# Fifteen of sixteen x2 row blocks transposed by DMA instead of TensorE in an attention and feed-forward layer

**Profile.** One profiled execution on the slowest core, in us unless ns is written; L12 is line 12 of the kernel. 1 busy time (PEld: TensorE's weight loads), 2 busy tenths in 40 slices (PEclk: granted clock), 3 DMA queues, 4 the chain that ended last, 5 costly groups with the idle time before them and its releaser, 6 DMA issues.

```text
span 2788.3 us, 33873 instructions; the slowest of 8 cores (2779.4 to 2788.3 us)
## 1 busy us (share of the span) xinstructions
PE 2744.0 (98%) x13048; PEld 1258.8 (45%) x13048; DVE 1546.5 (55%) x1760; ACT 846.0 (30%) x762; POOL 364.8 (13%) x290
## 2 busy tenths in 40 slices
PE   8999999999999999999999999999999999999998
PEld 4544444444444444444444444444444444444443
DVE  1321123339997866758777777777733661226614
ACT  0464545640001112234555555555510000200002
POOL 2000000000000001320000000000000480003900
PEclk9999999999999999999999999999999999999999
DMA  9999999978989987984666677666687894657953
GB/s 162 294 332 292 302 267 233 300 218 206 217 244 246 251 239 200 273 248 154 203 203 204 208 215 215 212 200 199 207 274 238 270 315 182 245 208 266 300 196 136
DMA packets 226559, 653.58 MB, mean 234 GB/s; under 512 B 12128, under 2 KB 155744, under 8 KB 174688
## 3 DMA queue, kind: packets, MB, share of 16 engines
q1 hardware_dynamic: 126144, 452.78, 49.5%
q0 software_dynamic: 34592, 118.54, 18.8%
q10 hardware_dynamic: 65664, 80.09, 10.7%
HBM read 563.31 MB, written 138.41 MB: 252 GB/s over the span
## 4 chain that ended last, share of the span: by engine, by line
PE 94%; DMA 3%; DVE 2%; issue 1%; SPq 0%; DVEq 0%; ACT 0%; POOL 0%; ACTq 0%; POOLq 0%
PE ps L740 27%; PE ps L852 14%; PE ps L815 11%; PE ps L639 8%; PE ps L701 8%; PE ps L671 8%; PE ps L659 8%; PE ps L727 5%; PE ps L571 4%; DMA w_c<-stg 2%; DMA xa<-x_ck 1%; DMA ha<-h_c 1%; SPq L517 0%; PE ps L712 0%; DVE hs L1211 0%
## 5 line engine op out<-in xcount | busy, mean ns | idle before, releaser
L815 PE MATMUL ps<-wb,ha 128*128 128x512 fp8e4 x1536 | 332.0, 379 | 0.0
L1403 ACT ACTIVATE sb<-sb 128x2048 f32<-128x2048 f32 x128 | 244.0, 1907 | 185.4 <-DMA sb<-w_t 185.4
L740 PE MATMUL ps<-xt,pq 128*128 128x512 bf16 x1024 | 231.8, 379 | 3.7 <-DVE ub L1130 1.7
L852 PE MATMUL ps<-wb,ha 128*128 128x512 fp8e4 x1024 | 227.5, 382 | 6.0 <-DVE rw L1337 6.0
L740 PE MATMUL ps<-x,pq 128*128 128x512 bf16 x1024 | 231.6, 379 | 1.4 <-ACT x L1435 1.4
L740 PE MATMUL ps<-xt,pqs 128*128 128x512 bf16 x1024 | 231.6, 379 | 1.2 <-DVE xt L1067 0.7
L815 PEld LDWEIGHTS ps<-wb,ha 128*128 128x128 bf16 x1536 | 150.3, 98 | 181.2
L727 PE MATMUL ps<-mm,xf 128*128 128x512 bf16 x1024 | 223.6, 379 | 3.5 <-DVE xz L1081 3.5
L1530 ACT ACTIVATE sqd<-rw 128x2048 bf16<-128x2048 f32 x15 | 28.7, 1910 | 639.6 <-DVE rw L1326 618.8
L639 PE MATMUL ps<-wr,gg 128*128 128x512 bf16 x1024 | 221.3, 379 | 0.8 <-DVE gg L919 0.8
L659 PE MATMUL ps<-tt,wr 128*128 128x512 bf16 x1024 | 221.2, 379 | 0.0
(11 more groups left out here) (140 smaller groups left out, 3212.3 us busy)
## 6 DMA issues: line engine op xcount, KB each, us to landing
sb<-w_t SPq DMA_DIRECT2D x128, 1024.0 KB, 11.0
qs<-w_t SPq DMA_DIRECT2D x128, 1024.0 KB, 9.0
ha<-h_c SPq DMA_DIRECT2D x28, 2048.0 KB, 13.1
wb<-w_c SPq DMA_DIRECT2D x48, 1024.0 KB, 7.3
h_c<-hst ACTq DMA_DIRECT2D x32, 1024.0 KB, 7.6
wb<-w_l SPq DMA_DIRECT2D x32, 1024.0 KB, 10.3
h_c<-hss ACTq DMA_DIRECT2D x32, 768.0 KB, 11.9
w_c<-stg SPq DMA_DIRECT2D x27, 896.0 KB, 19.7
```

Source lines behind the costliest of these rows:

```text
L740: m = t.matmul(bank(h_bank[name] + c), w1_op(g, name, k), x2_op(name, k, c), start=(opens and k == 0), stop=(k == 7), skip_group_check=not ...
L815: mmi = t.matmul(bank(2 * i + c), h[:, o:o + P], w[:, k * H + c * 512:k * H + c * 512 + 512], start=(kg == 0 and k == 0), stop=(kg == 3 an ...
L852: m = t.matmul(bank(b + j), a[:, o + k * step + j * P:o + k * step + j * P + P], w[:, k * 512:k * 512 + 512], start=(opens and k == 0), st ...
L1403: a.activation(sb[i % 4][:], sb[i % 4][:], AF.Abs, accum_out=sacc[:, i:i + 1]).then_inc(a_st, 1)
```

**Old kernel.**

| | before |
|---|---|
| median of 3 runs | 2791.03 us |
| the profiled execution's own time | 2789.86 us |
| its span, slowest core | 2788.3 us |
| spans of the eight cores | 2779.4 to 2788.3 us |
| granted clock of TensorE, lowest and highest core | 0.997, 0.999 of full |
| TensorE busy | 2744.0 us, 98% |
| VectorE busy | 1546.5 us, 55% |
| ScalarE busy | 846.0 us, 30% |
| DMA, mean over the span | 234 GB/s |

**Reference program.**

```python
q, k, v = x @ Wq, x @ Wk, x @ Wv                    # [S, E], S = E = 2048
scores = q.T @ k / sqrt(64)                         # [E, E], over the sequence
attn = (softmax(scores, -1) @ v.T).T @ Wo
x = layernorm(x + attn)                             # x2 below
w1_q, w2_q = absmean_quant(w1), absmean_quant(w2)   # values -1, 0, 1
h = gelu(x @ w1_q.T + b1)                           # 8192 wide
y = layernorm(x + h @ w2_q.T + b2)
```

**Patch.** SyncE issues two DMA transposes per row block, each of 128 x 1024 bf16 from xb straight into x2, for s = 0 to 14. TensorE's transposes and ScalarE's copy stay for s = 15 alone. Who waited for t_xt or a_xc (the reuse of xb, the first products, `x2_sums`) waits for the DMA's semaphores d_xt, one for each xb buffer. In SyncE's order a block's transposes stand behind the load of a w2 block and ahead of `xres(s + 3)`.

```diff
--- before.py
+++ after.py
@@ -72,6 +72,7 @@
         d_st = sems("d_st", 4)
         d_xr = sems("d_xr", 3)
         d_x2 = sems("d_x2", 3)
+        d_xt = sems("d_xt", 2)
         d_q = sems("d_q", 5)
         d_ws = sems("d_ws", 3)
         d_hs = sems("d_hs", 2)
@@ -449,6 +450,14 @@
                 def xres(s):
                     sy.dma_start(out=xz[s % 3][:], in_=rows(x_tm, s)).then_inc(d_xr[s % 3], 16)
 
+                def x2_turn(s):
+
+                    sy.wait_ge(v_xb, s + 1)
+                    for a in range(2):
+                        sy.dma_start_transpose(
+                            out=bass.AP(x2, a * 16384 + s % 2 * 8192 + s // 2 * P, [[32768, P], [H, 8], [1, P]]),
+                            in_=xb[s % 2][:, a * H:a * H + H]).then_inc(d_xt[s % 2], 16)
+
                 def qload(q):
                     if q < NQ:
                         which, j = qseq[q]
@@ -489,6 +498,8 @@
                         qload(y_tile(s) + 2)
                     if 13 <= s < 15:
                         qload(64 + s - 11)
+                    if s < NB - 1:
+                        x2_turn(s)
                     if s + 3 < NB:
                         sy.wait_ge(d_x2[s % 3], 16 * (s // 3 + 1))
                         xres(s + 3)
@@ -706,8 +717,6 @@
 
                 def x2_transposes(s):
                     t.wait_ge(v_xb, s + 1)
-                    if s >= 1:
-                        t.wait_ge(a_xc, s)
                     for d in range(NB):
                         m = t.transpose(tbank(6 + d // 8)[:, (d % 8) * P:(d % 8) * P + P],
                                         xb[s % 2][:, d * P:d * P + P], ident[:])
@@ -730,8 +739,6 @@
                     m.then_inc(t_y, 1)
                     if n == 3:
                         t.wait_ge(a_m, 64)
-                    if jc == 3 and s >= 1:
-                        x2_transposes(s - 1)
 
 
                 def product(g, name, c):
@@ -746,12 +753,14 @@
                 t.wait_ge(v_s, s_cnt(0, "P7"))
 
                 t.wait_ge(v_y, 61)
-                t.wait_ge(a_xc, 8)
+                for b in range(2):
+                    t.wait_ge(d_xt[b], 32 * 4)
                 product(0, "P1", 0)
                 t.wait_ge(v_xt, x_cnt(0, 0))
                 product(0, "P5", 0)
                 t.wait_ge(v_y, 62)
-                t.wait_ge(a_xc, 15)
+                t.wait_ge(d_xt[0], 32 * 8)
+                t.wait_ge(d_xt[1], 32 * 7)
                 product(0, "P1", 1)
                 x2_transposes(NB - 1)
                 t.wait_ge(v_y, 64)
@@ -759,7 +768,7 @@
                 product(0, "P6", 0)
                 t.wait_ge(a_c, 1)
                 product(0, "P2", 0)
-                t.wait_ge(a_xc, 16)
+                t.wait_ge(a_xc, 1)
                 product(0, "P2", 1)
                 t.wait_ge(v_xt, x_cnt(0, 1))
                 product(0, "P5", 1)
@@ -1050,8 +1059,13 @@
 
                     if (i, c) == (0, 0):
                         v.wait_ge(t_y, 64)
-                    if (i, c) == (0, 0) or (i, c) == (0, 1):
-                        v.wait_ge(a_xc, 8 * c + 8)
+                    if (i, c) == (0, 0):
+                        for b in range(2):
+                            v.wait_ge(d_xt[b], 32 * 4)
+                    if (i, c) == (0, 1):
+                        v.wait_ge(d_xt[0], 32 * 8)
+                        v.wait_ge(d_xt[1], 32 * 7)
+                        v.wait_ge(a_xc, 1)
                     part = lambda t, o: bass.AP(t, o + c * 512, [[t.shape[1], P], [H, 8], [1, 512]])
                     if i == 0:
 
@@ -1094,7 +1108,7 @@
                     v.scalar_tensor_tensor(mr[:], ns1[:], INV_E, rstd[:], op0=ALU.mult, op1=ALU.mult)
                     v.drain()
                     if s >= 2:
-                        v.wait_ge(t_xt, s - 1)
+                        v.wait_ge(d_xt[s % 2], 32 * (s // 2))
                     v.tensor_scalar(xb[s % 2][:], z[:], rstd[:], mr[:], op0=ALU.mult, op1=ALU.add
                                     ).then_inc(v_xb, 1)
                     v.tensor_scalar(z[:], z[:], rstd[:], mr[:], op0=ALU.mult, op1=ALU.add
@@ -1431,7 +1445,7 @@
                     a.copy(mm[:, i * E + jc * 512:i * E + jc * 512 + 512], bank(n % 8)).then_inc(a_m, 1)
 
                 def x2_copy(s):
-                    a.wait_ge(t_xt, s + 1)
+                    a.wait_ge(t_xt, 1)
                     a.copy(bass.AP(x2, s % 2 * 8192 + s // 2 * P, [[32768, P], [16384, 2], [H, 8], [1, P]]),
                            ps[:, 3072:4096].bitcast(BF16).rearrange("p (a b c) -> p a b c", a=2, b=8)
                            ).then_inc(a_xc, 1)
@@ -1460,15 +1474,13 @@
                     if s >= 1:
                         a.wait_ge(v_rec, s)
                     if s >= 2:
-                        a.wait_ge(t_xt, s - 1)
+                        a.wait_ge(d_xt[s % 2], 32 * (s // 2))
                     a.activation(xb[s % 2][:], xz[s % 3][:], AF.Square, accum_out=sq1[:]
                                  ).then_inc(a_sq, 1)
                     a.wait_ge(v_rec, s + 1)
                     if s >= 1:
                         a.wait_ge(v_z, s)
                     a.activation(rstd[:], rec[:], AF.Sqrt).then_inc(a_rs, 1)
-                    if s >= 1:
-                        x2_copy(s - 1)
                     if s in (4, 6, 8, 10, 12):
                         wstore(NMP + s // 2 - 2)
                     if s in (12, 13):
```

**After the run.** Run time went up by 1.6%.

The kernel became slower. Its time is 1.0164 of the time before, 95% interval [1.0143, 1.0185]: about 46 us more than the 2790.89 us of before. Five runs gave 2835.95 to 3342.06 us with a median of 3052.68 us; in three of them the cores of one die had a lower granted clock (0.82 to 0.91), and such runs are left out of this and every later comparison, which leaves 2835.95 and 2841.96 us here. The profiled execution took 2835.95 us.

A forecast was written before the change was run, and what follows sets the result against it. The prediction took TensorE to bound the kernel where the change acts. From 2791 us it took 17 us (15.8 of transposes, 1.4 of waiting), giving 2774, then gave back 5 us for w_c store delays: 2779 us, range 2768 to 2820.

The forecast's parts named there:

- 15.8 us leave TensorE: Row blocks: 15 of 16 blocks of 16 transposes leave TensorE's stream; all 256 took 16.9 us, so 15.8 us go.
- With them goes the first feed-forward products' wait of 1.4 us: First feed-forward products: their 1.4 us wait for ScalarE's copy into x2 was to vanish with the transposes.
- The transposes cost the DMA engines 2.1 us per row: DMA engines, row blocks: 0.52 MB added per row, at the w_c stores' 250 GB/s, estimated at 2.1 us.
- A good part of the 90% busy share is waiting: DMA engines, this stage: much of the busy share held for waiting, as single slices reach over 400 GB/s; most gain survives.
- The sum that the prediction made and set aside: DMA engines, per row: 13.4 us present work plus 2.1 us transposes, 15.5 us against TensorE's 13.9, if busy means work.
- the 17 us: Whole kernel: the gain if nothing else moved, transposes off TensorE plus the first products' wait, 2791 to 2774 us.
- The store of quantised weights suffers first: w_c store, 27.3 us to landing: its delay holds VectorE's next quantisation, then TensorE; 5 us taken off the gain.
- The strongest way to the other side: DMA engines: 2048 packets of 256 bytes take 8.3 us per row, half showing in ten rows; 2815 us; slower: 0.40.

**Why the prediction was wrong.**

The prediction was 2779 us, 2768 to 2820; measured were 2835.95 and 2841.96 us, 1.0164 of the time before. **Main cause:** DMA transposes are dear beside heavy traffic, and this stage already had its DMA engines 90% busy. In it a transpose of 256 KB holds SyncE for 6.0 us and has landed 14.5 us after its issue began (medians on the slowest core), so the two of a row block (128 rows, 64 matmuls) need some 20 us, an estimate from these medians, where the row's matmuls take 13.8. The normalised row stays in its buffer that long, and the engines that write the buffer next wait. With the other transfers of the stage cut to a small part the same transposes are issued in 1.4 us and land in 5.9, and the kernel takes 0.9955 of the time before; with plain copies of the same bytes in place of the transposes, in full traffic, it takes 0.9983 (1 KB pieces) or 1.0026 (256-byte pieces), with the transposes 1.0164.

- *15.8 us leave TensorE.* Right: its transposes went from 16.9 to 1.1 us, and with the stage's other transfers cut 12.6 us showed in the time. *With them goes the first feed-forward products' wait of 1.4 us.* It did not: they waited 3.9 us, for VectorE and for a transpose.
- *The transposes cost the DMA engines 2.1 us per row, at the rate of the stores of the quantised weights.* This term was mis-sized. Estimated from the share of time that SyncE's queue was busy, it is 6.0 us per row in this traffic; 3.5 beside light traffic; 2.9 for plain copies in 256-byte pieces and 1.1 in 1 KB pieces, both in this traffic. The rate of a plain store was no measure for a transpose. And the prediction had no term for the issue: SyncE was held 3.9 to 6.0 us per transpose (medians of the eight cores), against 0.6 us for a copy in 1 KB pieces and 1.2 in 256-byte pieces. The Trainium skill ("Advanced Engine Details and Errata", section X-Bar Transpose (TRN2)) says that transpose DMAs are as fast as regular DMAs. These traces don't agree: transposes instead of copies with as many packets cost 1.38% of the time.
- *A good part of the 90% busy share is waiting, so most of the gain survives.* This step failed. The sum that the prediction made and set aside, 13.4 us of DMA work plus the transposes against 13.9 us of matmuls, was the one to follow: with 6.0 us it gives 19.4 us per row, and the rows, which had lasted 14.7 to 15.0 us, lasted 16.8 to 18.0. It overshoots, so some of the busy share was waiting, but not enough to save the gain. Even copies in 1 KB pieces kept only 5 of the 17 us: with them the row matmuls waited 6.5 us and the first products 3.6 us for the copies, on the slowest core. Short stretches at over 400 GB/s were no proof of room.
- *The store of quantised weights suffers first.* Wrong: it landed in 21.8 us, before in 27.3. The wait went through the buffer of the normalised row, into which ScalarE also writes: ScalarE waited 135.8 us for the transposes to leave it, VectorE 106.1 us for ScalarE, TensorE's row matmuls 42.8 us for VectorE. Before, with TensorE's transposes freeing the buffer, these waits were 94.2, 31.8 and 3.5 us.
- *Unforeseen:* TensorE's granted clock fell in the stretches in which it waited, to 0.84 in one of 60 us, where it had been 1.00. The row matmuls took 392 ns on average instead of 379, 9.8 us in all.
- *The strongest way to the other side* (2815 us) had the direction right, for a reason that did not hold: 8.3 us per row by the count of 256-byte packets (8.2 by its own figures). Plain copies with that count took 2.9 us per row, by the same estimate as above, and left the time at 1.0026.

One rearrangement didn't help: with the transposes issued ahead of the weight loads, and Square writing to a tile of its own, the kernel took 1.0201. The chain of waits then ran through SyncE's issues. A third buffer, or another engine's queue for the transposes, wasn't tried. Late landing alone doesn't make the loss: plain copies landed 10.0 to 13.0 us after their issue (medians of the cores, both piece sizes), nearly as late as the transposes' 10.7 to 14.5, and the kernel took 0.9983 and 1.0026. What sets the transposes apart is the long issue and the time of the DMA engines; how much of the loss is either stays open, as both shrink together when the traffic does. Whether the kernel before would also gain from the smaller traffic wasn't tried; its row matmuls waited 3.5 us on the slowest core, so in this stage it had little to gain.

**What to carry to other kernels.**

Before moving work from a bound engine to the DMA engines, add its DMA time to the busy share of that very stage, and treat the share as real work until a run shows otherwise (here that sum was too high, 19.4 us against 16.8 to 18.0 per row, but it had the sign right). Cost a DMA transpose from a transpose in that traffic, issue and landing both, not from a plain store's rate; and ask which buffer it now holds and who writes it next. Two runs tell the price apart quickly: plain copies of the same bytes to the same places, and the transposes with the other traffic cut.

**What the runs showed of the hardware.**

- The issue of a DMA transpose on SyncE stretches with the traffic: shortest 1.2 us; median 1.4 us beside light traffic, 3.3 us without the loads of the weights to be quantised, 6.0 us in the full stage (slowest core of each run; 3.9 to 6.0 on the eight cores of the last); 25.6 us at the longest (with the issue moved ahead of the weight loads). Plain copies of the same size took 0.6 us (1 KB pieces) or 1.2 us (256 bytes). What stands behind it in SyncE's order waits as long: one pair of transposes held SyncE for 23.0 us before the next residual load was issued.
- Beside other transfers a transpose cost about 1.8 times as much of its queue's time as beside few (3.0 against 1.7 us for 256 KB, both estimates from the queue's share), and landed 2.5 times as late (14.5 against 5.9 us, medians from the start of the issue on the slowest cores).
